# A new order for the opening of a decoder block: own half first, weights of head 0 on a second DMA queue

### Which function is being tuned?

```python
x = x + attn(_layernorm(x), w_qkv, w_o)
# attn, per batch: x 512x512, 16 heads of 128
qkv = jnp.einsum('bsh,hf->bsf', x, w_qkv)
scores = jnp.einsum('bhqd,bhkd->bhqk', q, k) / jnp.sqrt(128)
probs = softmax(scores)
values = jnp.einsum('bhqk,bhkd->bhkd', probs, v)   # v times the column sums of probs
out = jnp.einsum('bsf,fh->bsh', values, w_o)
x = x + xattn(_layernorm(x), ctx, mask)
x = x + ffn(_layernorm(x), ...)
```

### Which lines change?

Tokens come in three transfers on SyncE (tile 0, tile 1, tiles 2 and 3 together, from an input laid out as 128 x 4 x 512 by the host). Head 0's weights come in two transfers issued by ScalarE (Q and K together, then V). On TensorE, the own halves of Q and K are projected ahead of the turns of tiles 2 and 3, then V, then the rest of K and the rest of Q. Own Q and the rest of Q lie in banks of their own and are split separately; the first two scores wait for own Q alone. ScalarE, VectorE and GpSimd take their work in the matching order. Core of the diff:

```diff
-            for t in range(NT - 1):
-                load_tokens(t)
-            load_first(Q)
-            load_tokens(NT - 1)
-            load_first(K)
-            load_first(V)
+            load_tokens(0, 0)
+            load_tokens(1, 1)
+            load_tokens(2, 3)
             load_weights(1)
...
@@ gpsimd
-            for t in range(NT):
+            def first_root(t):
                 pool.wait_ge(var_ready, t + 1)
                 inverse_roots(rstd[:, t:t + 1], var_eps[:, t:t + 1], rstd_ready)
-                if t == 1:
-                    w_low(0, Q)
+
+            first_root(0)
+            first_root(1)
+            w_low(0, Q)
             w_low(0, K)
+            first_root(2)
+            first_root(3)
+
+            pool.wait_ge(xn_ready, NT)
             w_low(0, V)
...
@@ tensor
+            def first_part(c, dst, at, fw, fx, start, stop):
+
                 for k in range(NK):
+                    mm = nc.tensor.matmul(dst, w_sp[:, 0, fw, c, k * DH:(k + 1) * DH], xT[:, fx, k, at],
+                                          start=start and k == 0, stop=stop and k == NK - 1)
                 return mm
...
+                if h == 0 and t < NTO:
+                    pe.wait_ge(q_own_split, 1)
+                elif t == 0 or h == 0:
+                    pe.wait_ge(q_split, h + 1)
                 if t == 0:
-                    pe.wait_ge(q_split, h + 1)
                     pe.wait_ge(k_hi, h + 1)
...
             pe.wait_ge(x_hi, NTO)
-            project_high(Q, q_ps[:, own], own)
+            pe.wait_ge(w_hi, Q + 1)
+            first_part(Q, q_own_ps[:, 0:OWN], own, HI, HI, True, False)
+            pe.wait_ge(w_split, Q + 1)
+            first_part(Q, q_own_ps[:, 0:OWN], own, LO, HI, False, False)
+            pe.wait_ge(w_hi, K + 1)
+            first_part(K, k_ps[:, own], own, HI, HI, True, False)
+            pe.wait_ge(x_split, NTO)
+            first_part(Q, q_own_ps[:, 0:OWN], own, HI, LO, False, True).then_inc(q_own_proj, 1)
+            first_part(K, k_ps[:, own], own, HI, LO, False, False)
+            pe.wait_ge(w_split, K + 1)
+            first_part(K, k_ps[:, own], own, LO, HI, False, True)
             first_turn(2)
             first_turn(3)
-            pe.wait_ge(x_split, NTO)
-            project_low(Q, q_ps[:, own], own)
-            project(K, 0, k_ps[:, own], own)
+            pe.wait_ge(w_hi, V + 1)
+            first_part(V, v_ps, own, HI, HI, True, False)
+            first_part(V, v_ps, own, HI, LO, False, False)
+            pe.wait_ge(w_split, V + 1)
+            first_part(V, v_ps, own, LO, HI, False, True).then_inc(v_proj, 1)
             pe.wait_ge(x_hi, NT)
-            project_high(Q, q_ps[:, rest], rest)
+            first_part(K, k_ps[:, rest], rest, HI, HI, True, False)
+            first_part(K, k_ps[:, rest], rest, LO, HI, False, False)
             pe.wait_ge(x_split, NT)
-            project_low(Q, q_ps[:, rest], rest).then_inc(q_proj, 1)
-            project(K, 0, k_ps[:, rest], rest).then_inc(k_proj, 1)
-            project(V, 0, v_ps, own).then_inc(v_proj, 1)
+            first_part(K, k_ps[:, rest], rest, HI, LO, False, True).then_inc(k_proj, 1)
+            project(Q, 0, q_rest_ps[:, 0:OWN], rest).then_inc(q_proj, 1)
...
@@ scalar
+            load_first(Q, K)
+            load_first(V, V)
             act.wait_ge(ones_ready, 1)
...
             w_high(0, K)
             w_high(0, V)
+            act.wait_ge(q_own_proj, 1)
+            nc.scalar.activation(qk[:, 0, 0, HI, own], q_own_ps[:, 0:OWN], ACT.Copy, scale=SCALE).then_inc(q_own_hi, 1)
             x_high(2)
             x_high(3)
-            for c in range(3):
-                w_high(1, c)
-            q_high(0)
+            w_high(1, Q)
+            copy_values(0)
             k_high(0)
-            copy_values(0)
+            w_high(1, K)
+            act.wait_ge(q_proj, 1)
+            nc.scalar.activation(qk[:, 0, 0, HI, rest], q_rest_ps[:, 0:OWN], ACT.Copy, scale=SCALE).then_inc(q_hi, 1)
+            w_high(1, V)
...
@@ vector
-            stats = [first_statistics(t) for t in range(NTO)]
-            moments = [first_moments(t, stats[t]) for t in range(NTO)]
-            for t in range(NTO):
-                first_variance(t, moments[t])
-            stats.append(first_statistics(2))
+            first_statistics(0)
+            first_statistics(1)
             first_norm(0)
             first_norm(1)
-            stats.append(first_statistics(3))
-            moments += [first_moments(t, stats[t]) for t in range(NTO, NT)]
-            for t in range(NTO, NT):
-                first_variance(t, moments[t])
             x_low(0)
+            x_low(1)
+            first_statistics(2)
+            first_statistics(3)
             first_norm(2)
             first_norm(3)
-            for t in range(1, NT):
-                x_low(t)
-            q_low(0)
+            dve.wait_ge(q_own_hi, 1)
+            nc.vector.scalar_tensor_tensor(qk[:, 0, 0, LO, own], q_own_ps[:, 0:OWN], SCALE,
+                                           qk[:, 0, 0, HI, own].bitcast(fp32), ALU.mult, ALU.subtract)\
+                .then_inc(q_own_split, 1)
+            x_low(2)
+            x_low(3)
             k_low(0)
```

More of the change, by code:

```diff
@@ L25, in decoder_half @@
     AX = mybir.AxisListType
-    SQ, D = A_x.shape
+    D = A_x.shape[2]
+    SQ = A_x.shape[0] * A_x.shape[1]
     OWN = SQ // 2
@@ L157, in decoder_half @@
         rrow_ps, lg_ps = score_ps[1], q_ps
+        q_own_ps, q_rest_ps = out_ps[1], out_ps[0]
+        own, rest = slice(0, OWN), slice(OWN, SQ)
         Y_PIECES = [(0, slice(0, D), k_ps[:, :]), (1, slice(0, D // 2), vc_ps[:, 0:D // 2]),
@@ L162, in decoder_half @@
         eT_ps = [score_ps[2], q_ps]
-        x_loaded = [sem(f"x_loaded{t}") for t in range(NT)]
-        w_first_loaded = [sem(f"w_first_loaded{c}") for c in range(3)]
+        x_loaded = [sem(f"x_loaded{t}") for t in range(NT - 1)]
+        w_first_loaded = {Q: sem("w_first_qk_loaded"), V: sem("w_first_v_loaded")}
         w_loaded = [sem(f"w_loaded{i}") for i in range(2)]
@@ L188, in decoder_half @@
         ffn_split = sem("ffn_split")
+        q_own_proj = sem("q_own_proj")
+        q_own_hi = sem("q_own_hi")
+        q_own_split = sem("q_own_split")
         q_proj = sem("q_proj")
@@ L263, in wait_weights @@
             if h == 0:
-                eng.wait_ge(w_first_loaded[c], 16)
+                eng.wait_ge(w_first_loaded[V if c == V else Q], 16)
             else:
@@ L280, in _, with load_tokens @@
         def _(sp):
[L281 to L286, removed]
+            def load_tokens(first, last):
+                sp.dma_start(x_rows[:, first:last + 1], A_x[:, first:last + 1]).then_inc(x_loaded[first], 16)
             def load_weights(h):
@@ L444, in project @@
                 return mm
-            def project_high(c, dst, at):
-                pe.wait_ge(w_split, c + 1)
+            def first_part(c, dst, at, fw, fx, start, stop):
                 for k in range(NK):
[L450 to L457, removed]
+                    mm = nc.tensor.matmul(dst, w_sp[:, 0, fw, c, k * DH:(k + 1) * DH], xT[:, fx, k, at],
+                                          start=start and k == 0, stop=stop and k == NK - 1)
                 return mm
@@ L522, in _ @@
             keep_warm(vc_ps, 3)
-            own, rest = slice(0, OWN), slice(OWN, SQ)
             pe.wait_ge(x_hi, NTO)
-            project_high(Q, q_ps[:, own], own)
+            pe.wait_ge(w_hi, Q + 1)
[9 more added lines that the diff above has]
+            first_part(K, k_ps[:, own], own, LO, HI, False, True)
             first_turn(2)
             first_turn(3)
-            pe.wait_ge(x_split, NTO)
-            project_low(Q, q_ps[:, own], own)
-            project(K, 0, k_ps[:, own], own)
+            pe.wait_ge(w_hi, V + 1)
[3 more added lines that the diff above has]
+            first_part(V, v_ps, own, LO, HI, False, True).then_inc(v_proj, 1)
             pe.wait_ge(x_hi, NT)
-            project_high(Q, q_ps[:, rest], rest)
+            first_part(K, k_ps[:, rest], rest, HI, HI, True, False)
+            first_part(K, k_ps[:, rest], rest, LO, HI, False, False)
             pe.wait_ge(x_split, NT)
-            project_low(Q, q_ps[:, rest], rest).then_inc(q_proj, 1)
-            project(K, 0, k_ps[:, rest], rest).then_inc(k_proj, 1)
-            project(V, 0, v_ps, own).then_inc(v_proj, 1)
+            first_part(K, k_ps[:, rest], rest, HI, LO, False, True).then_inc(k_proj, 1)
+            project(Q, 0, q_rest_ps[:, 0:OWN], rest).then_inc(q_proj, 1)
             def next_values(h):
@@ L688, in _, with load_first @@
         def _(act):
+            def load_first(first, last):
+                act.dma_start(w_raw[:, 0, first:last + 1].rearrange("p c n -> p (c n)"),
+                              A_wqkv[0, :, first:last + 1].rearrange("p c k d -> p (c k d)"))\
+                    .then_inc(w_first_loaded[first], 16)
+            load_first(Q, K)
+            load_first(V, V)
```

(31 more changed lines are left out.)

### What did one profiled run look like?

The page is one execution under the profiler, slowest core; times in us unless marked ns, Lnnn a source line. Parts: engine busy times, 40 slices in busy tenths (PEclk is TensorE's granted clock), DMA queues, the critical chain, the costliest instruction groups (busy, mean ns, idle before and its releaser), DMA issues.

```text
span 227.9 us, 4334 instructions; the slowest of 8 cores (226.9 to 227.9 us)
## 1 busy us (share of the span) xinstructions
PE 218.7 (96%) x1114; PEld 180.9 (79%) x1114; DVE 143.3 (63%) x323; ACT 120.8 (53%) x274; POOL 138.8 (61%) x148
## 2 busy tenths in 40 slices
PE   7489999999999999999999999999999999998995
PEld 6379888888887888888888888888888887775984
DVE  2574667475778685647474747474747476467572
ACT  2353856464626775747474747474747454245210
POOL 1484476767675797887878787878787834010500
PEclk9999999999999999999999999999999999999999
DMA  6945102493626150505050505050501010000002
GB/s 142 294 126 196 74 1 92 152 325 85 227 91 197 66 184 3 183 1 185 4 185 0 187 0 185 0 190 0 184 0 49 0 47 1 0 1 3 0 1 95
DMA packets 7321, 21.42 MB, mean 94 GB/s; under 512 B 1344, under 2 KB 1728, under 8 KB 7168
## 3 DMA queue, kind: packets, MB, share of 16 engines
q1 hardware_dynamic: 7296, 21.13, 28.6%
HBM read 20.61 MB, written 0.52 MB: 93 GB/s over the span
## 4 chain that ended last, share of the span: by engine, by line
PE 87%; DVE 4%; DMA 3%; issue 2%; ACT 1%; SPq 1%; POOL 1%; DVEq 0%; ACTq 0%; POOLq 0%
PE score_ps L462 19%; PE k_ps L427 7%; PE k_ps L426 7%; PE k_ps L428 7%; PE q_ps L427 6%; PE q_ps L426 6%; PE q_ps L428 6%; PE vc_ps L428 3%; PE vc_ps L427 3%; PE vc_ps L426 3%; DMA x_rows<-in_x 3%; PE out_ps L426 3%; PE out_ps L428 3%; PE out_ps L427 3%; PE score_ps L623 2%
## 5 line engine op out<-in xcount | busy, mean ns | idle before, releaser
L354 POOL TENSOR_TENSOR w_sp<-w_raw,w_sp 128x512 fp32r<-128x512 f32 x48 | 63.9, 1338 | 12.9 <-ACT w_sp L698 12.8
L871 DVE TENSOR_REDUCE negm<-score_ps 128x1 f32<-128x512 f32 x63 | 43.2, 691 | 36.9 <-PE score_ps L462 36.7
L732 ACT ACTIVATE E<-score_ps,negm 128x512 f32<-128x512 f32 x63 | 43.2, 688 | 28.1 <-DVE negm L871 28.1
L462 PE MATMUL score_ps<-qk 128*128 128x512 f32 x189 | 49.4, 395 | 0.3 <-ACT E L732 0.3
L462 PEld LDWEIGHTS score_ps<-qk 128*128 128x128 f32 x189 | 34.1, 188 | 8.3 <-issue 1.8
L698 ACT ACTIVATE w_sp<-w_raw 128x512 fp32r<-128x512 f32 x48 | 29.6, 623 | 8.5 <-DMA w_raw<-in_wqkv 8.5
L890 DVE SCALAR_TENSOR_TENSOR acc<-E,rz,acc 128x256 f32<-128x256 f32 x45 | 26.2, 582 | 7.8 <-DVE rz L878 7.8
L427 PE MATMUL k_ps<-xT,w_sp 128*128 128x512 f32 (+1 forms) x68 | 26.0, 382 | 0.0
L351 POOL TENSOR_TENSOR acc_sp<-acc,ones 128x256 fp32r<-128x256 f32 x15 | 9.2, 614 | 27.6 <-DVE acc L890 27.6
L426 PE MATMUL k_ps<-xT,w_sp 128*128 128x512 f32 (+1 forms) x68 | 26.0, 382 | 0.0
L428 PE MATMUL k_ps<-xT,w_sp 128*128 128x512 f32 (+1 forms) x68 | 25.9, 381 | 0.0
(11 more groups left out here) (199 smaller groups left out, 413.1 us busy)
## 6 DMA issues: line engine op xcount, KB each, us to landing
w_raw<-in_wqkv SPq DMA_DIRECT2D x15, 768.0 KB, 5.8
wo_raw<-in_wo SPq DMA_DIRECT2D x16, 256.0 KB, 3.8
x_rows<-in_x SPq DMA_DIRECT2D x4, 256.0 KB, 4.0
W_raw<-in_WT SPq DMA_DIRECT2D x1, 1024.0 KB, 6.8
w_raw<-in_wqkv SPq DMA_DIRECT2D x3, 256.0 KB, 7.1
xaw_raw<-in_xaw SPq DMA_DIRECT2D x1, 640.0 KB, 6.4
BT_raw<-in_BT SPq DMA_DIRECT2D x1, 512.0 KB, 6.1
bias_b<-in_bias SPq DMA_DIRECT2D x1, 256.0 KB, 5.9
```

What stands on the lines that cost most here:

```text
L354: return nc.gpsimd.tensor_tensor(dst, src, hi.bitcast(fp32), ALU.subtract)
L462: return nc.tensor.matmul(score_bank(h, t)[:, :], qk[:, h % 2, 0, fq, t * P:(t + 1) * P], qk[:, h % 2, 1, fk, :], start=start, stop=stop)
L732: nc.scalar.activation(E[:, h % 2, t], score_bank(h, t)[:, :], ACT.Exp, bias=negm[:, h % 2, t:t + 1], accum_out=zsum[:, h % 2, t:t + 1])\
L871: nc.vector.tensor_reduce(negm[:, h % 2, t:t + 1], score_bank(h, t)[:, :], AX.X, ALU.max, negate=True).then_inc(max_ready, 1)
```

### What were the times without the change?

| what | value |
| --- | --- |
| time, median of 3 runs | 229.09 us |
| the three runs, of which the profile is not listed apart | 229.06, 229.09, 252.0 us |
| the profiled execution: its span (slowest core, core 3) | 227.9 us |
| granted clock, die 0 / die 1 | 1.000 / 0.990 |
| TensorE busy | 218.7 us (96%) |
| VectorE / ScalarE / GpSimd busy | 143.3 / 120.8 / 138.8 us |
| chain of waits: TensorE / DMA / VectorE | 87% / 3% / 4% |
| loads of tokens, 256 KB each, issue to landing | 4.0 us median |
| loads of head 0's weights, 256 KB each | 7.1 us median |

### What happened to the run time?

Change in run time: +2.8%.

The change makes the kernel slower: 235.82 us (median of 4 runs) against 229.14 us, ratio 1.0279 with a 95% interval of 1.0260 to 1.0299, or 6.4 us more. The forecast was 226.7 us. One run on either side was disturbed (255.08 and 252.0 us); the ratio leaves both out. The profiled execution took 236.03 us; its span is 234.5 us on its slowest core, core 2, against 227.9 us before.

A forecast was written before the change was run, and what follows sets the result against it. The prediction took the end to be set by how soon TensorE can start head 0's scores, held by the tokens in the opening. 1.9 us less work plus a 0.5 us earlier last turn gave 2.4 us less, 226.7 us; range 225.0 to 228.9 us.

The forecast's parts named there:

- Where it would show: From head 0's scores on, TensorE is busy in all 14.10 us, so opening savings should reach the end nearly whole.
- Less work behind the last turn, 1.9 us: Between the last token tile's turn and first scores, own Q and own K move ahead, leaving 4.3 us: 1.9 us less.
- The last turn I expect 0.5 us earlier: In the opening, tiles 2 and 3 no longer queue behind Q's weights, so the last turn comes 0.5 us earlier.
- both own projections done by 13 us: In the opening, own Q and own K would be finished by 13 us, hidden behind the tokens' arrival.
- Sum: 1.9 + 0.5 = 2.4 us less: Whole kernel: 1.9 us less work behind the last turn plus a 0.5 us earlier last turn, giving 226.7 us.
- the inverse roots of tiles 2 and 3: In the opening, these stand behind two weight splits, limiting how much earlier the last turn comes; no separate size given.
- The way to the other side: Weights delay tiles 2 and 3 by 2.7 us or more, last turn about 16.7 us, TensorE idles, end 229.9 us.
- The chance of 0.03 for slower by 2%: Whole kernel: over 2% slower was given 0.03, within 2% 0.93, over 2% faster 0.04.

### Why was the prediction wrong: token tiles 0 and 1 came late, and the order of work gave little?

The main cause of the measured 6.4 us is that token tiles 0 and 1 land late. Tile 1 landed at 12.3 us instead of by 4.6 us, for two reasons that the forecast mis-sized or left out, the tokens' new layout in memory and the second queue beside them; each alone made the kernel before 1.3% slower. The first scores went from 20.86 to 28.00 us.

1. **Where it would show: right.** The forecast said that TensorE is full once the scores begin, so that what the opening gains or loses reaches the end. The scores start 7.1 us later and the span is 6.6 us longer; in the 14 us behind them TensorE is busy for all 14.00. On every core of every kernel with the new order it took 206.3 to 206.7 us from the first scores to the end, whether they started at 19.5 or at 28.0 us.

2. **Less work behind the last turn, 1.9 us: right.** From the last turn to the scores it took 6.8 us before and 4.7 us after.

3. **"The last turn I expect 0.5 us earlier": this is the step that failed.** The last turn came at 23.30 instead of 14.03 us. The forecast also had both own projections done by 13 us; they ended at 23.0 us, and at 13.4 us with the old loads under the new order. Three parts can be told apart.
   - *The layout of the tokens was not in the sum.* The host now stores a tile's 128 rows of 2 KB each 8 KB apart. The kernel before with this one change took 233.03 us, 1.29% more (0.89 to 1.69%); in the first 8 us four of its cores moved 72 to 91 GB/s and the other four 161 to 169 GB/s, against 167 to 188 GB/s before, and tile 1's statistics started 1.6 to 4.5 us later, core by core. Taking the layout back where all loads were in one queue brought the kernel from 232.45 to 228.68 us (ratio 1.0137 to 0.9928). Why rows 8 KB apart are slow was not tried.
   - *The second queue was priced too low.* The forecast named this risk, weights taking the tokens' transfer rate, but only for tiles 2 and 3. It struck tiles 0 and 1, which before had no other queue beside them. Moving the weights alone to ScalarE's queue in the kernel before cost 1.32% (232.42 us); taking them back to SyncE's in the kernel after gained 3.4 us (to 232.45 us). In the first 8 us after the change ScalarE's queue moved 0.56 MB and the tokens' queue 0.40 MB. The Trainium skill, page "DMA: Bandwidth & Descriptors", section "Issuing engines are not separate DMA queues", says that loads from different engines end up on the same 16 DMA engines and interleave; this trace agrees, with both queues under way together; with the second queue alone the cores of the kernel before moved no more in sum, 152 to 182 GB/s each instead of 167 to 188.
   - *The new order ties everything to tile 1.* Before, tiles 0 and 1 had slack: the chain hung on tile 3, and VectorE idled 1.43 us for tile 2 ahead of tile 0's norm. In the new order tile 0's norm waits for tile 1's statistics on VectorE, and the statistics of tiles 2 and 3 stand behind the low parts of both. From tile 1's statistics to the scores it took 15.6 us after the change and 15.7 us with one queue, and 14.5 to 15.7 us over all their cores, so each us of delay of tile 1 moved the scores by about one.

4. **"Sum: 1.9 + 0.5 = 2.4 us less": the order alone does not bring it either.** With all loads as before and only the new order of work the kernel took 228.35 us, ratio 0.9951 (0.9916 to 0.9986), about 1.1 us less. Part of that is the latest core of before, core 3, whose first scores came at 19.87 instead of 20.86 us. On the median core they came at 19.78 against 19.66 us: the work behind the last turn fell by 2.0 us, but the last turn came 2.1 us later, since tiles 2 and 3 had to wait for VectorE and not for their load. The forecast named the loads and the inverse roots of tiles 2 and 3 as what could hold them, and not VectorE's low parts. The rest of the measured gain lies after the first scores (206.4 to 206.7 us from there to the end, against 207.0 to 208.1 us before), and its cause stays open.

5. **The way to the other side** was half of the mechanism (the weights taking transfer rate; the layout was not in it), with the wrong size and the wrong tiles: 229.9 us was named, 235.82 came, and the range up to 228.9 us left no room for it. The chance of 0.03 for slower by 2% was far too small: the rows it rested on all had the tokens in one queue and in the old layout, and said nothing of either change.

Step by step from the kernel before: new order and larger transfers, 228.68 us (0.9928); then the tiled tokens, 232.45 us (1.0137); then the second queue, 235.82 us (1.0279). The layout's step is 2.1% here and 1.3% in the kernel before; that late tiles cost more where everything hangs on tile 1 would explain it, but is not shown. The larger transfers by themselves cost nothing that shows: with them and without them, in one queue and with plain tokens, it was 228.68 and 228.35 us.

The low clock is a consequence, not a cause. TensorE had nothing to do for 7.94 us before its first turn at 14.27 us; the granted clock was 0.57 in 8 to 11 us and 0.50, or 1.2 GHz, from 11 to 21 us. With 24 more filler products it was 1.00 and 0.83, and the kernel took 235.58 us, ratio 1.0278 against 1.0279. The last turn moved by 0.2 us, because VectorE's norm of tile 3 then ended last. The part of the low clock that the filler did not remove was not priced.

### What carries over to other kernels?

When a kernel begins by waiting for a small load, give that load the DMA engines alone, and keep its bytes together in memory; a second queue put loads beside it here, not behind it, and what it spares is issue slots of 0.43 us on SyncE. Read every changed transfer as a change of its own, its layout on the host too, even where bytes and sizes stay the same, and look at which tile's landing starts the longest chain in the *new* order, for that is the one that must not slip. A new order that shortens the work behind one wait can hang the kernel on another: add up the in-order engine between the loads and that wait, not just the engine that is full.

### What did the runs show of the hardware?

Loading 128 rows of 2 KB that lie 8 KB apart brought the tiles in later than the same rows one behind another, and unevenly. In the first 8 us one core of each pair that shares a sequence (0 and 1, 2 and 3, 4 and 5, 6 and 7) moved 72 to 91 GB/s and the other 161 to 169 GB/s, where every core moved 167 to 188 GB/s before. The statistics of tile 1 began at 6.8 us on core 1 and at 9.1 us on core 7. With all loads in one queue under the new order it was the same, 78 to 88 and 147 to 159 GB/s; with two queues it was 111 to 150 GB/s, without such a split. Why is open. The DMA engines were reported as equally busy either way, 0.65 on core 7 at 75 GB/s and 0.66 on core 6 at 169 GB/s, so their busy share is no measure of what they deliver.

The granted clock fell after TensorE had been idle (0.57 in 8 to 11 us, with no instruction in it) and stayed at 0.50 for the next 10 us although TensorE was busy for 5.89 of them; it read 0.95 in 22 to 23 us, after TensorE had been busy without a pause from 18 us on. With filler kept up to 12.2 us it read 1.00 in 8 to 11 us and 0.83 in 11 to 21 us. The Trainium skill, page "TensorE: Matmul & The Clock Gate", section "Part 1: The HAM clock gate", states that the throttled state is the default and that activity releases it; the rise at 22 us agrees with the release, while a throttled default does not show in this row, which reads 1.00 in 0 to 8 us although TensorE starts at 1.4 us. Bringing the clock back from 0.50 to 0.83 gained nothing that can be measured here.
